# Softmax denominators of an attention kernel: sums of two key blocks on GpSimd ahead of the ones matmuls

**Profiler page.** How to read it: one execution, slowest core, us unless ns; L and a number is a source line. 1 busy time by engine, 2 the same in 40 slices (tenths; PEclk the granted TensorE clock), 3 DMA queues, 4 the chain that set the end, 5 groups by cost and what they waited for, 6 DMA issues and landing times.

```text
span 2330.8 us, 39636 instructions
## 1 busy us (share of the span) xinstructions
PE 1887.9 (81%) x12407; PEld 928.8 (40%) x12408; DVE 1311.9 (56%) x3797; ACT 1068.8 (46%) x1898; POOL 732.1 (31%) x755
## 2 busy tenths in 40 slices
PE   6999989898989989897978879897625776777754
PEld 2233333333333333333333333333325665666642
DVE  6557757575756657575756757573542333333335
ACT  2455536454544536454444536354303544454432
POOL 1111140413233140413324140403353555555530
PEclk8999999898989989898989999898757788888865
DMA  2120220302022020202112020201033333322249
GB/s 71 46 55 10 55 66 19 84 10 75 21 64 60 25 66 27 77 10 75 40 46 62 23 74 12 75 1 39 30 121 99 114 115 110 92 79 80 78 136 321
DMA packets 130826, 155.29 MB, mean 67 GB/s; under 512 B 19678, under 2 KB 93170, under 8 KB 130688
## 3 DMA queue, kind: packets, MB, share of 16 engines
q1 hardware_dynamic: 113408, 117.76, 18.5%
q0 software_dynamic: 16896, 35.69, 4.6%
q10 hardware_dynamic: 384, 0.00, 0.0%
HBM read 65.03 MB, written 55.84 MB: 52 GB/s over the span
## 4 chain that ended last, share of the span: by engine, by line
PE 64%; DVE 9%; issue 9%; another core or an unknown queue 9%; ACT 4%; SPq 3%; DMA 1%; DVEq 0%; ACTq 0%; POOL 0%; POOLq 0%
PE psum L1602 10%; PE psum L1538 10%; PE psum L1556 10%; PE psum L1575 9%; PE psum L1664 6%; DVE rowmax L1182 5%; PE psum L1651 4%; PE psum L1404 2%; PE psum L1559 2%; PE psum L1432 1%; PE psum L1444 1%; PE psum L1640 1%; PE psum L1411 1%; PE psum L1478 1%
## 5 line engine op out<-in xcount | busy, mean ns | idle before, releaser
L1182 DVE TENSOR_REDUCE rowmax<-psum 128x1 f32<-128x512 f32 x1024 | 675.7, 682 | 356.0 <-PE psum L1602 261.9
L1602 PE MATMUL psum<-arena 128*128 128x512 bf16 x1024 | 369.0, 395 | 98.1 <-DVE rowmax L1182 60.2
L776 ACT ACTIVATE probs<-psum 128x1024 f32<-128x1024 f32 x256 | 248.5, 1021 | 265.7 <-PE psum L1559 256.8
L1602 PEld LDWEIGHTS psum<-arena 128*128 128x128 bf16 x1024 | 93.1, 98 | 590.8 <-DVE rowmax L1182 382.8
L776 ACT ACTIVATE arena<-psum 128x1024 f32<-128x1024 f32 x256 | 247.8, 1019 | 170.2 <-PE psum L1559 170.2
L599 POOL DMA_INDIRECT sorted_scratch<-rows,slot_idx x256 | 250.2, 977 | 168.4 <-DVE slot_idx L1169 93.4
L1556 PE MATMUL psum<-qk 32*128 32x512 f32 x2048 | 298.1, 652 | 1.2 <-ACT probs L776 0.8
L1664 PE MATMUL psum<-probs 128*128 x1088 | 184.5, 324 | 91.7 <-ACT probs L844 87.8
L1664 PEld LDWEIGHTS psum<-probs 128*128 128x128 f32 x1088 | 173.9, 234 | 121.8 <-issue 113.9
L1651 PE MATMUL psum<-qk 128*128 128x256 f32 x544 | 172.8, 448 | 30.3 <-issue 11.4
L651 POOL TENSOR_TENSOR d<-z,gsum 128x1024 f32<-128x1024 f32 x16 | 30.8, 1928 | 516.0 <-DVE gsum L1236 516.0
(11 more groups left out here) (201 smaller groups left out, 2526.1 us busy)
## 6 DMA issues: line engine op xcount, KB each, us to landing
arena<-part SPq DMA_DIRECT2D x256, 128.0 KB
qk<-sorted_scratch SPq DMA_DIRECT2D x136, 144.0 KB
probs<-y_scratch SPq DMA_DIRECT2D x64, 256.0 KB, 5.0
x_in<-in_x_dram SPq DMA_DIRECT2D x16, 512.0 KB, 3.6
x_res<-in_x_dram SPq DMA_DIRECT2D x16, 512.0 KB, 4.3
t_scratch<-t SPq DMA_DIRECT2D x16, 512.0 KB
arena<-t_scratch SPq DMA_DIRECT2D x8, 1024.0 KB
out_dram<-probs SPq DMA_DIRECT2D x32, 256.0 KB, 5.2
```

What stands on the lines that cost most here:

```text
L776: a.activation(prob_groups[kb][:, 2 * i:2 * i + 2, :].rearrange("p s n -> p (s n)"), st_pair[i], ACT.Exp, scale=float(C) ** -0.5).then_inc ...
L1182: v.tensor_reduce(rowmax[:, half, kh, h, j:j + 1], ps[:, :], AX.X, ALU.max)\
L1602: t_.matmul(ps[:, :], qs1[:, par, h, qb * P:(qb + 1) * P], ks1[:, par, h, kh * HALF:(kh + 1) * HALF], start=True, stop=True)\
```

**Starting point.**

| what | value |
|---|---|
| time, median of 3 runs (lowest to highest) | 2334.59 us (2333.39 to 2340.22) |
| time of the profiled execution | 2332.55 us |
| span of the profiled execution | 2330.8 us |
| PE busy | 1887.9 us, 81% |
| DVE busy | 1311.9 us, 56% |
| ACT busy | 1068.8 us, 46% |
| POOL busy | 732.1 us, 31% |
| mean granted clock of PE, whole span | 0.878 |
| 600 to 700 us: busy us of PE, DVE, ACT, POOL; granted clock | 88.50, 63.74, 49.32, 29.17; 0.93 |
| 650 to 660 us: the same, of 10 us | 6.55, 3.22, 0.42, 7.55; 0.67 |
| 660 to 670 us: the same, of 10 us | 6.99, 5.13, 5.26, 0.00; 0.69 |
| 670 to 680 us: the same, of 10 us | 10.00, 6.24, 6.87, 0.00; 1.00 |
| ACT's wait before L724 at 662.27 us | 9.26 us, for something outside the profile |

**Reference program.**

```python
# x: (16, 128, 32, 32): 16 images, 128 channels, N = 1024 positions; 4 heads of 32 channels
xn = (x - run_mean) * (inv * gamma) + beta
q, k, v = split(einsum('oc,bchw->bohw', qkv_w, xn) + qkv_b)
attn = softmax(q^T k / sqrt(128), over the 1024 keys)          # 16 images x 4 heads x 1024 x 1024
av = attn v
x = x + einsum('oc,bchw->bohw', out_w, av) + out_b
# then, per token: layer norm, a linear attention with 8 heads of 16 (added),
# layer norm, and a mixture of 8 experts of which the 2 largest gates count (added)
```

**Patch.** Before, PE read all 8 groups of a half for the denominators, in two parts (a and b), whose results DVE turned and added. Now GpSimd adds each odd group to the even group beside it, in fp32 and in place, in 8 pieces of 256 columns for each pair, once PE has used both groups for the values. PE's ones matmuls read only the 4 sums of a half, and run as one accumulation, in two consecutive quarters. DVE turns the result once and takes the reciprocal. ACT writes the exps of the next half first into the odd groups, which are free when their pair's sum is made, and from the fifth on into the even ones, which are free when the denominators are made (ring_slots). The diff has more than that: the places of all pieces (AT) are new; PE issues the values and denominators of a quarter before its scores; ACT issues the small pieces of an even quarter between the two exps; and in the projection the matmul of x_res with the identity is a transpose, issued first, on which the product of avn and woT accumulates.

```diff
-    SUMMED = ()
+    PAIRS, SUM_PARTS = 4, 8
+    SUMMED = (0, 1, 2, 3)
...
+    DEN_STEPS = ((0, (0, 1)), (1, (2, 3)))
+
+    def ring_slots(n):
+
+        slots = list(range(NKB))
+        for _ in range(n):
+            slots = slots[1::2] + slots[0::2]
+        return slots
...
-            def sum_pair(b, s):
-
-                pool.wait_ge(probs_used, 8 * b + s + 1)
-                even, odd = prob_groups[2 * (s % 4)], prob_groups[2 * (s % 4) + 1]
-                for h in (0, 2):
-                    g.tensor_tensor(even[:, h:h + 2, :], even[:, h:h + 2, :], odd[:, h:h + 2, :], ALU.add)\
-                     .then_inc(summed, 1)
+            def sum_pair(b, half, i):
+
+                n = 2 * b + half
+                pool.wait_ge(probs_used, PAIRS * n + i + 1)
+                slots = ring_slots(n)
+                even, odd = (prob_groups[slots[2 * i + k]].rearrange("p h n -> p (h n)") for k in (0, 1))
+                width = NH * HALF // SUM_PARTS
+                for c in range(SUM_PARTS):
+                    cols = slice(c * width, (c + 1) * width)
+                    last = g.tensor_tensor(even[:, cols], even[:, cols], odd[:, cols], ALU.add)
+                last.then_inc(summed, 1)
...
-                        if j == 0:
-
-                            before_half = 2 * b + half - 1
-                            if before_half >= 0:
-                                act.wait_ge(probs_used, 4 * before_half + kb // 2 + 1)
-                                act.wait_ge(den_turned, 2 * before_half + kb // 4 + 1)
+                        n = 2 * b + half
+                        if n >= 1 and kb in SUMMED:
+                            act.wait_ge(summed, len(SUMMED) * (n - 1) + SUMMED.index(kb) + 1)
+                        elif n >= 1 and kb <= PAIRS:
+                            act.wait_ge(den_ready, n)
+                        group = prob_groups[ring_slots(n)[kb]]
                         for i in range(2):
                             act.wait_ge(st_ready, 32 * b + 4 * s + j + i + 1)
-                            a.activation(prob_groups[kb][:, 2 * i:2 * i + 2, :].rearrange("p s n -> p (s n)"), st_pair[i],
+                            a.activation(group[:, 2 * i:2 * i + 2, :].rearrange("p s n -> p (s n)"), st_pair[i],
                                          ACT.Exp, scale=float(C) ** -0.5).then_inc(exp_done, 1)
+                            if i == 0:
+                                pieces(q, pair, p)
...
-                        t_.matmul(o, avn[:, k * P:(k + 1) * P], woT[:, :], start=True, stop=False)
-                        last = t_.matmul(o, x_res[:, k * P:(k + 1) * P], ident[:, :], start=False, stop=True)
+                        t_.transpose(o, x_res[:, k * P:(k + 1) * P], ident[:, :])
+                        last = t_.matmul(o, avn[:, k * P:(k + 1) * P], woT[:, :], start=False, stop=True,
+                                         skip_group_check=True)
...
-            def denominators(name, b, step):
-
-                half, part_ = int(name[3]), "ab".index(name[4])
-                i = 2 * part_ + step
-                if i in SUMMED:
-                    n = SUMMED.index(i) + len(SUMMED) * (2 * b + half)
-                    pe.wait_ge(summed, 2 * n + 2)
-                groups = (2 * i,) if i in SUMMED else (2 * i, 2 * i + 1)
-                for kb in groups:
-                    for h in range(NH):
-                        last = t_.matmul(shared_ps[HD * h:HD * h + HD, :], ones[:, 0:HD], prob_groups[kb][:, h, :],
-                                         start=(step == 0 and kb == groups[0]), stop=(step == 1 and kb == groups[-1]))
-                if step == 1:
-                    last.then_inc(shared_ready, 1)
+            def denominators(b, half, pairs):
+
+                n = 2 * b + half
+                slots = ring_slots(n)
+                for i in pairs:
+                    if i in SUMMED:
+                        pe.wait_ge(summed, len(SUMMED) * n + SUMMED.index(i) + 1)
+                    else:
+                        pe.wait_ge(probs_used, PAIRS * n + i + 1)
+                    groups = (2 * i,) if i in SUMMED else (2 * i, 2 * i + 1)
+                    for kb in groups:
+                        for h in range(NH):
+                            last = t_.matmul(shared_ps[HD * h:HD * h + HD, :], ones[:, 0:HD],
+                                             prob_groups[slots[kb]][:, h, :], start=(kb == 0),
+                                             stop=(kb == groups[-1] and i == PAIRS - 1))
+                if pairs[-1] == PAIRS - 1:
+                    last.then_inc(den_ready, 1)
```

More of the change, by code:

```diff
@@ L80, in conv_attention_hybrid_kernel @@
     out_v = out.rearrange("b c h w -> b c (h w)")
-    AT = {'den1b': 0, 'q0': 2, 'k0': 3, 'q1': 4, 'k1': 6, 'rank': 5, 't2_0': 7, 'den0a': 8, 't2_1': 10, 'proj0': 11, 'proj1': 12, 'mrow1': 13, 'v0': 14, 'v1': 18, 'den0b': 16, 'z2T0': 15, 'z2T1': 19, 'logits': 20, 'zT0': 22, 'zT1': 23, 'den1a': 25, 'mrow0': 30, 'gram': 28, 'usum': 31, 'xn': 0, 'values1': 1, 'values0': 17, 'x_bias': 31, 'ln1': 10, 'z2': (12, 13, 14, 15), 'gexp': 21, 'ln0': 16, 'z': (18, 18, 20, 20), 'square': 24, 'ln_heads': 24, 'split': (0, 1, 2, 3), 'norm1': 9, 'norm0': 25, 'd16': 22, 'u': 26, 'scatter': (9, 11, 12, 14, 15, 17, 19, 21), 'max1': 12, 'max0': 29, 'kv1': 0, 'kv2': 0, 'kv3': 5, 'slot_numbers': 7, 'stats1a': 8, 'stats1b': 10, 'deviations1': 11, 'gate': (21, 23, 23, 23, 24, 24, 24, 25, 25, 26, 26, 26, 27, 27, 27, 29), 'prefix': (27, 27, 27, 28, 28, 28, 28, 30), 'stats0a': 11, 'stats0b': 16, 'deviations0': 18, 'gsum': 21, 'ss': 25, 'heads': 25, 'turn': 1, 'den_sum': 3, 'sum': (6, 10, 14, 18)}
+    AT = {'q0': 2, 'k0': 3, 'q1': 4, 'k1': 7, 'rank': 1, 't2_0': 8, 't2_1': 10, 'proj0': 11, 'proj1': 12, 'mrow1': 13, 'v0': 14, 'v1': 15, 'z2T0': 17, 'z2T1': 18, 'logits': 19, 'zT0': 23, 'zT1': 27, 'mrow0': 29, 'gram': 28, 'usum': 30, 'xn': 1, 'values1': 0, 'values0': 17, 'x_bias': 27, 'ln1': 10, 'z2': (12, 14, 15, 17), 'gexp': 20, 'ln0': 16, 'z': (19, 19, 20, 20), 'square': 22, 'ln_heads': 26, 'split': (2, 3, 5, 6), 'norm1': 6, 'norm0': 30, 'd16': 20, 'u': 23, 'scatter': (9, 11, 12, 14, 17, 17, 20, 24), 'max1': 12, 'max0': 28, 'kv1': 2, 'kv2': 4, 'kv3': 4, 'slot_numbers': 2, 'stats1a': 8, 'stats1b': 10, 'deviations1': 11, 'gate': (20, 23, 23, 23, 24, 24, 24, 24, 25, 25, 26, 26, 26, 26, 27, 29), 'prefix': (27, 27, 27, 27, 28, 28, 30, 31), 'stats0a': 11, 'stats0b': 12, 'deviations0': 17, 'gsum': 20, 'ss': 25, 'heads': 26, 'turn': 1, 'den_sum': 2, 'sum': (5, 9, 13, 19), 'den1': 5, 'den0': 21}
     LAG = {
[3 rows of a table removed]
[3 rows of a table added]
     }
     SHARED = {n: (AT[n], LAG[n]) for n in LAG}
-    SUMMED = ()
+    PAIRS, SUM_PARTS = 4, 8
+    SUMMED = (0, 1, 2, 3)
     ORDER = sorted(SHARED, key=lambda n: SHARED[n][0])
@@ L106, in turn @@
         it = 2 * pair + p
-        done = sum(in_range(SHARED[n][1], 0, k) for k in range(FIRST, it) for n in ORDER)
-        return done + sum(in_range(SHARED[n][1], 0, it) for n in ORDER[:ORDER.index(name)])
+        counted = [n for n in ORDER if n[:3] != "den"]
+        done = sum(in_range(SHARED[n][1], 0, k) for k in range(FIRST, it) for n in counted)
+        return done + sum(in_range(SHARED[n][1], 0, it) for n in counted[:counted.index(name)])
     def at_quarter(q, pair, p):
@@ L133, in row_target @@
         return (0, 1, r) if r < 4 else (1, 0, r - 4) if r < 8 else (1, 1, 0)
-    DENOMINATORS = tuple((SHARED[n][0], SHARED[n][1], int(n[3]), "ab".index(n[4])) for n in ORDER if n[:3] == "den")
+    DENOMINATORS = tuple((SHARED[n][0], SHARED[n][1], int(n[3])) for n in ORDER if n[:3] == "den")
+    DEN_STEPS = ((0, (0, 1)), (1, (2, 3)))
[4 more added lines that the diff above has]
+        return slots
     def parts_made(b, c):
@@ L214, in conv_attention_hybrid_kernel @@
                        for k in range(4)] + [probs[:, 4 * k:4 * k + 4, :] for k in range(4)]
-        rcol = sb("rcol", [P, 3, HALF // 32])
+        rcol = sb("rcol", [P, HALF // 32])
         rden = sb("rden", [P, HALF])
@@ L313, in conv_attention_hybrid_kernel @@
         av_out = sem("av_out")
+        den_ready = sem("den_ready")
         den_turned = sem("den_turned")
@@ L465, in _ @@
             sp.wait_ge(probs_used, 8 * B)
-            sp.wait_ge(den_turned, 4 * B)
+            sp.wait_ge(den_turned, 2 * B)
             sp.dma_start(w1, L1_ffn_W1.rearrange("e c h -> c e h")).then_inc(experts_in, 16)
@@ L626, in iteration @@
                             if q == at % QUARTERS and in_range(lag, pair, p):
-                                sum_pair(image(lag, pair, p)[0], 4 * half + i)
+                                sum_pair(image(lag, pair, p)[0], half, i)
                     if in_range(1, pair, p):
@@ L738, in piece, with pieces @@
                      .then_inc(z2T_ready, 1)
+            def pieces(q, pair, p):
+                for name in at_quarter(q, pair, p):
+                    if name[:3] != "den":
+                        piece(name, pair, p)
```

(48 more changed lines are left out.)

**Forecast.** The prediction took PE to set the pace in attention, busy 88.5 of 100 us. Savings of 123 us (ones matmuls) and about 40 us (projection), some 160 us, less 60 us coming back, gave 2235 us, range 2175 to 2325.

**Outcome.** New time over old: 0.9564, so faster.

The changed kernel takes 2236.66 us (median of 9 runs, 2218.86 to 2243.87) against 2333.99 us before: ratio 0.9564, 95% interval 0.9535 to 0.9593, 4.4% faster.

A forecast was written before the change was run, and what follows sets the result against it.

The forecast's parts named there:

- the projection: Identity matmuls of the projection on PE, replaced by 8 transposes per image: 2 to 3 us per image, about 40 us gained.
- what comes back: 60 us taken off the savings: the stretch where engines wait, PE's longer waits for DVE's maxima, and some late sums.
- Halved ones matmuls: Half of PE's 128 ones matmuls per image in attention go: 7.7 us per image, 123 us, nearly all on the path.
- PE's savings don't shorten it: About 15 us per period, at 650 to 665 us: PE, DVE and ACT wait during GpSimd's scatters, whatever PE saves.
- Adds on GpSimd: 8 sums per image at 5.5 us, 44 us on top of 29: 73 us in a period of 90, fitting with little slack.
- the rival: GpSimd's adds near 9 us a sum, 101 us per image, so GpSimd sets the period: 2370 us; chance of slower 0.11.

**Why the prediction was right, and which of its reasons were not.**

The forecast was 2235 us, 2175 to 2325; 2236.66 us was measured. The time was right, the reasons only in part: two misjudged terms (the projection, and what comes back) and one gain that it didn't see cancel each other, so that the closeness of the number is luck.

**Main cause.** The kernel is 4.4% faster mainly because GpSimd's 16 scatters of each image are no longer issued in one nearly unbroken run of 20 us (2, then 14). Toward the end of that run ACT, DVE and at last PE came to a stop, and ACT resumed only 3.3 to 4.1 us after the last scatter had started. Now the sums stand between the scatters, and each waits for PE, so that they come in runs of 6, 6, 2 and 2. Three measurements show it. Pauses between the scatters, added alone to the kernel before, took it to a ratio of 0.9483, 121 us faster. The new order, with full ones matmuls and adds of 16 columns, had 0.9668, 78 us faster. That same kernel with its scatters put back into one run had 1.0172, so the breaks are worth 118 us there, and the rest of the new order shows no gain of its own. Handing half of the denominators to GpSimd, which is what the change is named for, is worth 24 us net, from 0.9668 without to 0.9564 with it: the halved matmuls gain about as much as the breaks, 117 us, but their adds cost 93.

**Halved ones matmuls, forecast at 123 us, nearly all on PE's path.** The matmuls that went were 118 us (246.2 to 128.0). Making all of them again in the changed kernel cost 85 us, and in the new order with the adds cut to 16 columns the halving gave 117 us. But in the old order it gave only 58 us: PE reached the stop of each period earlier and stood there longer, for from 100 to 1400 us its waits for ACT before the projection summed to 145.1 us in place of 45.0. So that the saving lies on the path holds only once the stop is short.

**"PE's savings don't shorten it", said of the 15 us stretch in which all wait while GpSimd issues scatters.** The sentence is true, as the last number shows, but the stretch was read too wide: from 650 to 660 us PE was busy for 6.55 us, and in the timeline ACT stood from 653.0 to 662.3 us, DVE from 653.3 to 662.1 and PE only from 658.9 to 663.0. The step that failed is that I looked no further. I did not ask what the change does to the scatters themselves, which the sums between them break into shorter runs. ACT's longest wait of this kind went from 12.9 to 5.3 us. The new order gained 78 us, or 121 us where pauses alone broke the run in the old one, and the forecast had nothing for it.

**Adds on GpSimd, forecast at 5.5 us a sum, fitting its idle time.** The size was right: 5.5 us from first to last. They fitted (GpSimd was busy for 76% of 100 to 1400 us), and the rival, adds so slow that GpSimd sets the period (9 us each, 2370 us) didn't come true. But 60 us were taken off for everything that comes back, and the adds alone cost 93 us (with adds of 16 columns the changed kernel took 2142.1 us). The price shows at DVE and at PE. DVE's busy time is 90 us longer with the adds, in small operations on SBUF: mean 608 ns in place of 218 for one on 64 columns, while the maxima from PSUM stay at 682. I had counted PE's waits for maxima, not a conflict between two engines. At PE about half of the price shows as slower matmuls, 1772.2 us busy in place of 1726.7 for the same number, at a granted clock of 0.94 in place of 0.98 from 100 to 1400 us. How the 93 us divide by cause, between the conflict and GpSimd's late sums (POOL is 8% of the chain), was not separated.

The Trainium skill (SBUF — State Buffer, section "SBUF: two separate sides") says that VectorE with two SBUF inputs and GpSimd take a shared port pair as an exclusive lock, held for a whole instruction, and do not divide its bandwidth. The runs agree: with each sum as one instruction of 4.5 us, DVE's operation on negm (two inputs in SBUF, 16 columns) took 4589 ns in the mean, 229 in the median of the kernel before, and the kernel 2411.9 us. They show more than the page states: one such operation took 10.8 us and outlasted two adds and a multiply of GpSimd that followed each other at once, though it had begun 0.5 us before the first add, while GpSimd issued a scatter.

**Projection, forecast at 40 us.** Wrong in sign: with the old form put back, the changed kernel was 20 us faster (0.9479). The old lines looked dear because they mostly stood in the stretch at the lower clock (0.67 granted from 650 to 660 us): the matmul of woT with avn (L1432) had a median of 421 ns there, and 275 ns in its new place. The old form in the new place has the same 275 ns in the mean. So what its rows lost came with the move out of the stop, not with the transpose.

**The sum.** Forecast: 123 + 40 - 60 = 103 us. Measured steps: 78 us for the new order and projection, 117 for the halved matmuls, less 93 for the adds, 102 us. The two sums agree though their terms don't: the forecast had nothing for the order, 40 us for a projection that cost 20, and 60 for adds that cost 93.

**Open.** What ACT, DVE and PE wait for while a run of scatters is issued is outside the profile. The runs show that pauses remove it; they don't show what the resource is. The DMA engines were not full: busy for 0.18 of 650 to 660 us, and idle from 660.6 us, when the last scatter's packets had gone, until after ACT had resumed at 662.3. Nor was the change built on top of the pauses. In the old order with pauses the halving gave 81 us (0.9483 to 0.9135), and the adds cost 93 us in the new order; by an estimate from these two, GpSimd's sums would have gained nothing there.

**What to carry to other kernels.**

When several engines stop together once per period for something that the profile doesn't name, look at what another engine does without a pause at that time, and put pauses into it before moving work away from the busiest engine: here one added wait (0.9483) beat the whole change (0.9564). Work moved to GpSimd is better cut into short pieces where VectorE has short operations on SBUF that others wait for (8 pieces 2236.66 us, one piece 2411.9 us). A line that looks dear may only stand in a stretch at the lower clock; compare its mean elsewhere before rewriting it.

**What the runs showed of the hardware that was not expected.**

- GpSimd's indirect transfers, issued one after the other at 1.28 us, go with a stop of ACT, DVE and PE. In the two kernels with the old order and no pauses, ACT resumed 3.3 to 4.1 us after the start of the last one in 21 of the 22 periods between 300 and 1400 us; after runs of 6 it resumed after 2.1 to 3.0 us in most cases. It is not always held to the end: in the new order with one run of 16, ACT resumed in the midst of a run (at 665.3 us of one from 653.9 to 673.1 us) and was held again. With pauses in the old order, in runs of 6, 4, 4 and 2, ACT's waits of this kind were at most 1.0 us. The DMA engines were only 0.18 busy in the second half of such a run (650 to 660 us).
- A DVE operation with two inputs in SBUF, 0.23 us alone, took up to 10.79 us beside GpSimd adds of 4.53 us, and reductions from PSUM were not slowed (682 ns in all kernels).
- One add of 2048 columns takes GpSimd 4.53 us, 8 of 256 columns 5.5 us from first to last. The division costs GpSimd 1 us a sum, and the kernel is 7% faster for it (2236.66 against 2411.9 us).
